# Graph attention block: masks kept untransposed, first stage in another order, later masks on VectorE

### What is the reference?

```python
h = jnp.maximum(_layernorm(x, axis=-1), 0.0)
hs, ht = layer_norm(h, g1, b1), layer_norm(h_target, g1, b1)
hs, ht = where(nodemask, hs, 0), where(nodemask, ht, 0)
q = (ht @ Wq + bq).reshape(T, H, HD) / sqrt(HD)
k = (hs @ Wk + bk).reshape(S, H, HD)
v = (hs @ Wv + bv).reshape(S, H, HD)
logits = jnp.einsum('thd,shd->hts', q, k)
logits = jnp.where(adj[None] != 0, logits, -1e30)
ctx = jnp.einsum('hts,shd->thd', softmax(logits), v).reshape(T, D)
ht = layer_norm(ht + where(nodemask, ctx @ Wo + bo, 0), g2, b2)
return x + ht + gelu(ht @ W1) @ W2
```

### What was edited?

The score matmul now takes the mask as it lies: four blocks of 128 x 128 of it are the weights, with the negative identity moving, ahead of the product of keys and queries in the same bank. All transposed masks, their turns and copies go. All 8 halves of each block's mask are made by VectorE in one operation each. Keys lie by source block, with heads in another order, so that one quarter of a placing serves two heads; the early scores wait for that quarter. The first stage is re-ordered on all engines; `prob` has 8 slots for 7; the feed-forward weights get their own room and are loaded in the first stage.

```diff
-SLOTS = 7
+SLOTS = 8
+MASK_DVE = [(0, 6), (1, 2), (1, 7), (2, 4), (3, 1), (4, 1), (4, 5), (5, 2)]
 # scores (TensorE)
-mm(score[n % 2][:, :], kT[0:ROWS + 1, h, m * P:(m + 1) * P], q_block(k)[0:ROWS + 1, h, :], True, False)
-mm(score[n % 2][:, :], nidentb[:, :], mask_T[:, k % 2, m, :], False, True).then_inc(score_ready, 1)
+for t in range(TT):
+    mm(score[n % 2][:, t * P:(t + 1) * P], mask_nat[:, k % 2, t, m * P:(m + 1) * P], nidentb[:, :],
+       t == 0, False, skip_group_check=True)
+last = mm(score[n % 2][:, :], kT[0:ROWS + 1, m // TT, h, m % TT * P:(m % TT + 1) * P],
+          q_block(k)[0:ROWS + 1, h, :], False, True, skip_group_check=True)
 # early_scores (TensorE)
-if e in (0, TT):
-    pe.wait_ge(k_placed[2 * half], PLACE)
-    pe.wait_ge(k_placed[2 * half + 1], PLACE)
+if u in (0, 2) and t == 0:
+    for c in (2 * half, 2 * half + 1):
+        if u == 0:
+            pe.wait_ge(k_first[c], FIRST)
+        else:
+            pe.wait_ge(k_placed[c], PLACE - FIRST)
 # steps (TensorE)
-if (r, s) in mt_at(k):
-    turn_later_mask(k + 1, mt_at(k)[r, s])
 # steps (ScalarE)
-if s in masks:
-    mask_op(*masks[s])
 # steps (VectorE)
-if (r, s) in mt_at(k):
-    mask_out(k + 1, mt_at(k)[r, s])
-if k + 1 < NTB and (r, j) in made_at(k):
-    make_mask(k + 1, TT + made_at(k).index((r, j)))
+if k + 1 < NTB and (r, j) in MASK_DVE:
+    make_mask(k + 1, MASK_DVE.index((r, j)))
 # SyncE, first stage
-load_adj(0, 5)
...
 place_k(0)
-load_adj(0, 6)
-place_k(1)
-load_adj(0, 7)
-place_k(2)
-place_k(3)
+for i in range(TT, PAIRS):
+    load_adj(0, i)
+for c in range(1, NTB):
+    place_k(c)
+sp.wait_ge(v_ready, NT // 2)
+for i, (dst, w) in enumerate(((w1, W1), (w2, W2))):
+    sp.dma_start(dst, w.rearrange("(c p) n -> p c n", p=P)).then_inc(w_in[i], 16)
 # TensorE, first stage
-for g in range(1, 4):
-    turn_rows(g + 1)
-    project(g)
-    values(g - 1)
-for i in range(2):
-    early_scores(0, i)
-project(4)
-values(3)
-done = 1
-for i in range(NT // 4, NT // 2):
-    turn_first_mask(i - NT // 4)
-    for i2 in range(2):
-        early_scores(done, i2)
-    done += 1
-    values(i)
-for e in range(done, RAMP):
-    for i in range(2):
-        early_scores(e, i)
-    turn_first_mask(e - 1)
-turn_first_mask(PAIRS - 1)
+project(1)
+turn_rows(2)
+values(0)
+turn_rows(3)
+project(2)
+values(1)
+turn_rows(4)
+project(3)
+values(2)
+project(4)
+for e in range(TT):
+    for i in range(2):
+        early_scores(e, i)
+    values(e + 3)
+values(7)
+for e in range(TT, RAMP):
+    for i in range(2):
+        early_scores(e, i)
 # ScalarE, first stage: 16 mask_op and 8 first_mask_out go; the table of Exp is loaded ahead of features(4)
 # VectorE, first stage: make_mask(0, 0..7) spread among the parts; target_stats(1), (2) moved ahead of low_parts(2)
```

More of the change, by code:

```diff
@@ L44, with head_of @@
 PLACE = 12 * 16
-ADJ_RING = 5
+FIRST = 3 * 16
 GROUPS = ("t0", 0, 1, 2, 3)
 SHIFT_STEP = 8
-MT_FIRST = {(4, 5): 0, (5, 1): 1, (5, 4): 2, (5, 11): 3, (5, 14): 4, (6, 1): 5, (6, 4): 6, (6, 11): 7}
-MT_LATER = {(0, 13): 0, (1, 11): 1, (1, 14): 2, (2, 5): 3, (5, 1): 4, (5, 4): 5, (5, 11): 6, (5, 14): 7}
 MEAN_AT = {(0, 1): 0, (0, 4): 1}
-CT_AT = {(1, 1): 0, (1, 4): 1}
-WO_AT = {(2, 1): 0, (2, 11): 1}
-QT_AT = {(3, 1): 0, (3, 4): 1}
+CT_AT = {(2, 1): 0, (2, 4): 1}
+WO_AT = {(2, 11): 0, (3, 1): 1}
+QT_AT = {(3, 5): 0, (3, 11): 1}
 QP_AT = {(4, 1): 0, (4, 11): 1}
-HT_AT = {(6, 1): 0, (6, 4): 1}
+HT_AT = {(7, 1): 0, (7, 4): 1}
 BF_AT = {(0, 4): 0}
[L64 to L67, removed]
+MASK_DVE = [(0, 6), (1, 2), (1, 7), (2, 4), (3, 1), (4, 1), (4, 5), (5, 2)]
+SUM_AT = [(0, 5), (0, 11), (1, 3), (1, 9)]
+NORM_AT = [(0, 4), (0, 7), (1, 3), (1, 6)]
 DVE_LO = (2, 6, 10, 14)
[L73 to L79, removed]
+def head_of(r):
+    return r % 2 * TT + r // 2
 def aux_job(u, s):
@@ L147, in adj_use, with masks_dve @@
     if k == 0:
[L148 to L162, removed]
+        return i, 1
+    return i % 2, 1 + (k - 1) * TT + i // 2 + 1
+def masks_dve(k, i):
+    return PAIRS * k + i + 1
 def gnn_kernel(nc, x, adj, nodemask, h_target, ln1_scale, ln1_bias, Wq, bq, Wk, bk, Wv, bv, Wo, bo,
@@ L271, in gnn_kernel @@
         vec_in, node_in, cols_ready, wk_in, wv_in, wq_in, wo_in = sem("vec_in"), sem("node_in"), sem("cols_ready"), sem("wk_in"), sem("wv_in"), sem("wq_in"), sem("wo_in")
-        adj_here = [sem(f"adj_here{i}") for i in range(ADJ_RING)]
-        k_placed, q_placed = [sem(f"k_placed{i}") for i in range(NTB)], [sem(f"q_placed{i}") for i in range(NTB)]
+        adj_here = [sem(f"adj_here{i}") for i in range(PAIRS)]
+        k_first, k_placed, q_placed = [sem(f"k_first{i}") for i in range(NTB)], [sem(f"k_placed{i}") for i in range(NTB)], [sem(f"q_placed{i}") for i in range(NTB)]
         ones_placed = sem("ones_placed")
@@ L317, in value_bank @@
         def value_bank(i):
-            return early[1][:, i % 2 * TB:(i % 2 + 1) * TB] if i < NT // 4 else (ctx, aux)[i % 2][:, :]
+            if i < 2:
+                return early[1][:, i * TB:(i + 1) * TB]
+            return (score if i < 4 else (ctx, aux))[i % 2][:, :]
         def raw_of(k):
@@ L326, in mask_ready, with masks_free @@
         def mask_ready(eng, k, h):
-            if h == 1:
-                eng.wait_ge(mask_dve, TT * (k + 1))
+            eng.wait_ge(mask_dve, masks_dve(k, h * TT + TT - 1))
+        def masks_free(eng, k):
+            if k == 1:
+                for c in range(NTB):
+                    eng.wait_ge(k_first[c], FIRST)
+                    eng.wait_ge(k_placed[c], PLACE - FIRST)
             else:
-                eng.wait_ge(mask_act, 2 * TT * (k + 1))
+                eng.wait_ge(score_ready, (k - 1) * H * STEPS)
         with nc.Block() as block:
@@ L341, in load_adj, with place, place_q @@
                     slot, use = adj_use(k, i)
[L342 to L348, removed]
+                    if k > 0:
+                        kk, ii = (k, i - 2) if i >= 2 else (k - 1, i + PAIRS - 2)
+                        sp.wait_ge(mask_dve, masks_dve(kk, ii))
                     sp.dma_start(adj_home(k, i), adj[k * TB + t * P:k * TB + (t + 1) * P, h * HALF:(h + 1) * HALF]).then_inc(
                         adj_here[slot], 16)
-                def place(dst, stage, terms, done):
+                def place(dst, stage, g, part, r, done):
+                    sp.dma_start(dst[r * HD:(r + 1) * HD, 2 * g:2 * g + 2, :].rearrange("p h t -> p (h t)"),
+                                 stage[g * HD:(g + 1) * HD, part, :, :].rearrange("p m t -> p (m t)")).then_inc(done, 16)
+                def place_q(k):
                     for g in range(TT):
[L355 to L360, removed]
+                        for r, part in enumerate((0, 1, 0)):
+                            place(q_block(k), q_stage, g, part, r, q_placed[k])
                 def place_k(c):
@@ L378, in _ @@
                 sp.dma_start(wkv[:, 1, :, :], Wv.rearrange("(c p) n -> p c n", p=P)).then_inc(wv_in, 16)
-                for i in range(ADJ_RING):
+                for i in range(TT):
                     load_adj(0, i)
                 sp.wait_ge(made, 1)
-                sp.dma_start(kT[SHIFT_ROW:SHIFT_ROW + 1, :, :].rearrange("o h s -> o (h s)"), ones16[:, :]).then_inc(ones_placed, 16)
+                sp.dma_start(kT[SHIFT_ROW:SHIFT_ROW + 1, :, :, :].rearrange("o c h t -> o (c h t)"), ones16[:, :]).then_inc(
+                    ones_placed, 16)
                 sp.wait_ge(kq_hi, DC)
@@ L469, in values @@
                     last.then_inc(v_ready, 1)
[L471 to L487, removed]
                 def early_scores(e, i):
@@ L837, in high_values @@
                     nc.scalar.activation(v_sb[:, 2 * i:2 * i + 2, :, 0:HD], bank, ACT.Copy).then_inc(v_hi, 1)
-                def first_mask_out(j):
-                    act.wait_ge(mT0_ready, j + 1)
-                    nc.scalar.activation(mask_T[:, 0, 2 * j:2 * j + 2, :].rearrange("p s t -> p (s t)"),
-                                         score[j % 2][:, :].bitcast(BF16), ACT.Copy).then_inc(mT0_act, 1)
-                def mask_op(k, o):
-                    i, step, half = o // 4, o % 4 // 2, o % 2
-                    part = slice(half * TB, (half + 1) * TB)
-                    dst = mask_half(k, i)[:, part]
-                    if step == 0:
-                        slot, use = adj_use(k, i)
-                        if half == 0:
-                            act.wait_ge(adj_here[slot], 16 * use)
-                        if k == 1 and o == 0:
-                            act.wait_ge(nT_masked, DC * NTB)
-                            for c in (2, 3):
-                                act.wait_ge(k_placed[c], PLACE)
-                        if k > 1 and o == 0:
-                            act.wait_ge(max_done, (k - 1) * H * PAIRS)
-                        nc.scalar.activation(dst, adj_home(k, i)[:, part], ACT.Square).then_inc(squared, 1)
-                    else:
-                        act.wait_ge(squared, 2 * (TT * k + i) + half + 1)
```

(85 more changed lines are left out.)

117 lines of the change are left out of this document (51 added, 66 removed).

### Where does the old version spend its time?

The page is one execution under the profiler, slowest core; times in us unless marked ns, Lnnn a source line. Parts: engine busy times, 40 slices in busy tenths (PEclk is TensorE's granted clock), DMA queues, the critical chain, the costliest instruction groups (busy, mean ns, idle before and its releaser), DMA issues.

```text
span 767.7 us, 17726 instructions
## 1 busy us (share of the span) xinstructions
PE 684.5 (89%) x6997; PEld 432.9 (56%) x7106; DVE 566.8 (74%) x969; ACT 488.9 (64%) x877; POOL 525.0 (68%) x505
## 2 busy tenths in 40 slices
PE   3684689999989899899998999999999898889998
PEld 2352545565555566565555665656556465447667
DVE  4623859887978878988888887987877896265651
ACT  3454557875668655767885576776556787676550
POOL 4430039986859887777997876789897899934430
PEclk9997989999999899999999999999999999999999
DMA  8165300110301000002110000130000003000001
GB/s 285 48 166 146 114 1 29 57 55 29 97 29 56 29 29 29 2 19 79 57 37 21 29 29 1 43 125 2 1 2 2 2 2 111 1 1 15 22 21 56
DMA packets 23858, 36.06 MB, mean 47 GB/s; under 512 B 2752, under 2 KB 19424, under 8 KB 23776
## 3 DMA queue, kind: packets, MB, share of 16 engines
q1 hardware_dynamic: 23776, 34.92, 14.8%
HBM read 26.49 MB, written 2.10 MB: 37 GB/s over the span
## 4 chain that ended last, share of the span: by engine, by line
PE 37%; POOL 8%; DVE 3%; ACT 2%; issue 2%; another core or an unknown queue 0%; DVEq 0%; ACTq 0%
PE score L420 15%; PE early L420 12%; PE ctx L420 6%; POOL prob_lo L1374 6%; PE aux L420 3%; DVE early L1172 1%; POOL mask_nat L1408 1%; ACT prob L873 1%; POOL mask_T L1414 1%; DVE prob_lo L1180 1%; PE aux L476 0%; ACT qT L1049 0%; DVE q_stage L1203 0%; ACT L873 0%
## 5 line engine op out<-in xcount | busy, mean ns | idle before, releaser
L1374 POOL TENSOR_TENSOR prob_lo<-prob 128x512 f16<-128x512 f32 x384 | 433.1, 1151 | 131.1 <-ACT prob L873 130.7
L873 ACT ACTIVATE prob<-score 128x512 f32<-128x512 f32 x512 | 304.9, 597 | 168.5 <-PE score L420 139.2
L420 PE MATMUL early<-kT,qT 96*128 96x512 f16 x512 | 194.9, 386 | 22.5 <-DMA kT<-mask_nat 9.8
L420 PE MATMUL score<-qT,kT 97*128 97x512 f16 x512 | 198.9, 388 | 10.7 <-ACT prob L873 9.2
L420 PE MATMUL ctx<-v_sb,prob 128*128 128x65 f16 x2048 | 194.1, 194 | 6.5 <-POOL prob_lo L1374 4.2
L420 PEld LDWEIGHTS ctx<-v_sb,prob 128*128 128x128 bf16 x2048 | 160.5, 98 | 68.3 <-ACT raw L895 12.7
L1172 DVE CUSTOM_DVE_ANT_0 early<-early,mask_nat,half_max 128x1024 f32<-128x1024 f32 x128 | 164.0, 1286 | 46.2 <-PE early L420 44.2
L420 PE MATMUL ctx<-v_sb,prob_lo 128*128 128x65 f16 x2048 | 192.9, 194 | 0.0
L1172 DVE CUSTOM_DVE_ANT_0 early<-early,mask_nat 128x1024 f32<-128x1024 f32 x128 | 156.9, 1230 | 42.4 <-PE early L420 36.0
L420 PEld LDWEIGHTS ctx<-v_sb,prob_lo 128*128 128x128 f16 x2048 | 144.9, 98 | 47.0 <-issue 6.2
L420 PE MATMUL score<-mask_T,nidentb 128*128 128x512 bf16 x403 | 156.0, 387 | 0.0
(11 more groups left out here) (165 smaller groups left out, 718.3 us busy)
## 6 DMA issues: line engine op xcount, KB each, us to landing
adj_in<-in_adj SPq DMA_DIRECT2D x28, 512.0 KB, 3.7
qT<-q_stage SPq DMA_DIRECT2D x48, 64.0 KB, 2.0
kT<-mask_nat SPq DMA_DIRECT2D x48, 64.0 KB, 2.1
raw<-in_x SPq DMA_DIRECT2D x4, 512.0 KB, 5.8
tgt<-in_L_gnn_h_target SPq DMA_DIRECT2D x4, 512.0 KB, 5.2
prob<-in_adj SPq DMA_DIRECT2D x4, 512.0 KB, 9.4
mask_nat<-in_L_gnn_W SPq DMA_DIRECT2D x2, 1024.0 KB, 6.3
mask_nat<-in_x SPq DMA_DIRECT2D x1, 2048.0 KB, 8.1
```

Of the source, the lines that this page charges most:

```text
L420: return nc.tensor.matmul(dst, w, m, start=start, stop=stop, **more)
L873: nc.scalar.activation(prob[:, n % SLOTS, :], score[n % 2][:, :], ACT.Exp).then_inc(exp_done, 1)
L1374: nc.gpsimd.tensor_tensor(prob_lo[:, n % SLOTS, :], prob[:, n % SLOTS, :], prob_hi(n % SLOTS), ALU.subtract).then_inc(lo_sem["pool"], 1)
```

### How long did it take before?

| | before |
|---|---|
| time, median of 3 runs | 769.35 us |
| the profiled execution: time / span | 769.7 / 767.7 us |
| TensorE busy | 684.5 us (89%) |
| VectorE busy | 566.8 us (74%) |
| GpSimd busy | 525.0 us (68%) |
| ScalarE busy | 488.9 us (64%) |
| granted TensorE clock, mean | 0.971 |

### Faster or slower?

The edit saved 4.0% of the run time.

The changed kernel takes 739.5 us (739.11 to 739.73), against 770.1 us for the kernel before in the same comparison: a ratio of 0.960 (0.957 to 0.963). The profiled execution has a span of 737.5 us, 30.2 us less than the 767.7 of before.

What follows compares the result with a forecast made beforehand. It took the start, held by SyncE's queue, and the steps, with TensorE nearly full and VectorE little less, as what matters: 769.4 - 14 (start) - 10 (steps) = about 745 us, range 733 to 758.

Steps and rivals of the forecast that it cites:

- the feed-forward end: End of the kernel, behind the steps: claimed to stay as it was, with no term in the sum.
- Start: Up to the first exponential: from 98.1 us to near 84 us, 14 us gained, with needed keys placed by about 75 us.
- What holds them is SyncE's queue: Start: the queue's placements, about 0.65 us each, the last 24 ending at 81.5 us, hold the last four maxima and first exponentials.
- Statistics and table load between the maxima and the first score: Start: these stood between and are moved ahead; maxima, shift and first score expected 8 to 10 us behind the keys.
- Steps: The steps, TensorE nearly full: 24 turns of 0.44 us go, 10.6 us of TensorE; counted as 10 us gained.
- Four mask blocks for one 512-column matmul, at no cost: Score matmuls in the steps: four 128-column blocks at 55 ns each cost the 0.22 us of the matmul they replace.
- ScalarE freed of masks, as a help to TensorE's score banks: Steps: ScalarE loses its masks, which delay exponentials and so TensorE's two score banks; no separate size given.
- VectorE about even: Steps: VectorE loses 24 copies (16.3 us) and gains 12 masks of 1.07 us (12.9 us).
- The way to 785 us: Steps: mask bursts on VectorE cost 36 us, start and turns gain 10 each; slower by over 0.5% had chance 0.04.

### Why the prediction came out right, and which of its terms missed

The main cause of the measured outcome, 770 to 739.5 us, is the re-ordered first stage: it brings the first exponential from 98.1 to 76.7 us, 21.4 of the 30.2 us by which the profiled span shrank. With four parts of the old order put back together, 12.2 of the 21.4 us are lost again. The second cause is the 24 turns of the mask, with their copies, that left the steps: putting them back alone costs 13 us.

- **745 us predicted, in a range of 733 to 758; 739.5 measured.** The two places named (start and turns) were the right ones, the feed-forward end did stay (100.9 us in both), and the gain was 5.5 us larger than the sum. That the steps came near their 10 us is partly luck, as told below.
- **Start: 14 us predicted, 21.4 measured. This is the mis-sized term.** The prediction kept the beginning of the placings at 37 us and only shortened what comes behind it, to 75 us for the keys of the second half. The length was right: from the first placement to the last one needed are 37.5 us (27.8 to 65.3, by the queue's pace of 36 placements in 23.75 us from 47.5), for 38 predicted. The beginning was not: it came 9.0 us earlier. By the traces TensorE projects the first queries at 18.8 us for 25.3, which is most of it. The order on VectorE adds to it: with the low halves of the queries alone put back to their old place, placing began 2.9 us later, the kernel took 744.7 us and the first exponential came 5.0 us later. Both moves were part of the re-ordering, and the sum had no term for them. The first exponential came 9.4 us behind the start of the last four maxima's scores, as predicted (8 to 10).
- **"What holds them is SyncE's queue": half right.** The queue held the kernel before, but not where the prediction had it: TensorE waited 9.8 us for placements ahead of its first pair of early scores, at 66.4 us. The last four pairs, at 85.4 us, followed its own projection, values and turns without a wait. In the changed kernel it waits for no placement at all. With the early scores made to wait for all 12 placements of each key block, not for 3, the kernel took 745.6 us and the first exponential came 3.5 us later, not by the 5.9 us of queue that nine placements take. And with the queries' low halves late, the queue itself stood still for 3.0 us, waiting for a projection. The start is one chain over VectorE, TensorE and the queue, and each limits a part.
- **Statistics and table load between the maxima and the first score: right.** With both alone put back there the kernel took 743.4 us, first exponential 4.4 us later.
- **Steps: 10 us predicted, 8.8 measured, but made up otherwise.** The turns were counted at 0.44 us each, 10.6 us; with them and their copies put back alone the kernel took 752.5 us, and the steps grew by 12.4 us to 572.3, which is 0.52 us a turn. That is 3.6 us more than the 568.7 of the kernel before, as a sum of both signs: by blocks 144.7, 143.9, 143.7 and 140.0 us, for 147.2, 144.2, 140.1 and 137.2 before. So other moved jobs gave some time and took more, and it is luck that this and the dearer turns nearly cancel to the predicted 10. The largest loss that a run shows is a new wait: the second norms of a finished block and VectorE's scale for them were moved so close together that ScalarE waited 2.5 us in each of three blocks, with the exponentials behind it. With the norms alone moved a few steps later the kernel took 734.0 us, 5.5 less, and the steps 555.1. The prediction had no term for it, since it read only the masks out of the new places in the steps.
- **The other moves inside the steps** are read from the traces, and no run took them apart. Two waits of the kernel before are gone (from 100 to 630 us: engine, line waited for, us in total, times, longest us):

```profile
PE aux L585 <- DVE q_stage L1203: 6.7, 3, 2.6
```

```profile
ACT mask_nat L860 <- DVE half_max L1172: 5.1, 2, 3.0
```

The first is TensorE's wait, three times, for rows of the finished block, whose turns now come a unit later; the second is ScalarE's, twice, for the maxima that must be done before it may write a mask. On the other side, the sixth unit of the second block became longer, with VectorE busy throughout, since the statistics and a mask now lie there, though it lost its turns. Before, then after (the unit's stretch and its us, then busy us and instructions of PE, PEld, DVE, ACT and POOL, the granted clock, DMA share, GB/s):

```profile
323.90:340.50 16.60, 16.43 (x173) 9.49 (x175) 13.66 (x22) 10.24 (x20) 11.73 (x11) 1.00 0.00 1
```

```profile
305.40:324.30 18.90, 15.88 (x234) 10.88 (x231) 18.76 (x30) 12.13 (x23) 15.75 (x14) 1.00 0.34 99
```

- **Four mask blocks for one 512-column matmul, at no cost: right.** Both take 0.22 us from start to start.
- **ScalarE freed of masks, as a help to TensorE's score banks: none shown.** With half of the later masks back on ScalarE the kernel took 739.6 us, the same. ScalarE waits most of all for scores (163.6 us from 100 to 630 us), so its own load sets little. The old places of these masks in the third and fourth block, with the wait above, were not put back.
- **VectorE about even: right in sum, not in place.** Its busy time in the steps is 466 us in both. The way to 785 us, in which masks in bursts hold up the maxima for 12 us a block, did not come: with half of the masks off VectorE, the first and the third block, which the clock left alone, take only 1.9 and 0.7 us less. But the full sixth unit is a small piece of it.
- The eighth slot was not in the sum: with only seven used the kernel took 741.2 us, 1.7 more.

What stays open is a part of the start. With four parts of it put back together (late statistics, whole placings, late queries, the first block's mask work) the first exponential came at 88.9 us and the kernel took 752.3 us. Of the 9.2 us to the 98.1 of before, 6.1 are the earlier beginning of the placings, and 3.1 have no place. The first block's mask work alone was worth 2.9 us of first exponential (743.7 us).

### What carries over to other kernels?

Where a first stage feeds a long steady one, look for the instruction that begins its longest serial chain (here the projection and the low halves of the queries, behind which 51 placements queue) and for what stands ahead of it on its own engine: with 2.6 us of other VectorE work put ahead of the low halves, the first exponential came 5 us later. A transpose whose result serves only as the moving side of an identity matmul can be dropped, by using the untransposed tile as weights: four blocks of 128 cost what one of 512 did, and the turn, its copy and their waits go. Moving masks between ScalarE and VectorE, which both wait for TensorE's scores much of the time, brought nothing here; but a small job put a few steps too near to its input holds up everything behind it on that engine, so look for waits that the kernel before did not have, and for a unit in which one engine is busy throughout.

### What did the runs show of the hardware that was not expected?

- The granted clock fell within one unit of the steady stage in some programs and not in others: the seventh unit of the second block, the one with the new wait, in which TensorE stands idle for 3.0 us. The changed kernel took 17.8 us for it at a granted clock of 1.00. With half of the later masks back on ScalarE it took 20.8 us at 0.84, with the same work of the unit:

```profile
324.30:342.10 17.80, 14.80 (x227) 10.90 (x228) 13.71 (x25) 13.26 (x26) 11.70 (x11) 1.00 0.01 2
```

```profile
321.90:342.70 20.80, 17.87 (x226) 12.73 (x227) 13.65 (x25) 13.26 (x25) 11.14 (x11) 0.84 0.01 2
```

In the unit ahead TensorE was busy for 15.9 of 18.9 us in both. With whole placings waited for, this unit took 20.9 us at 0.84, too, and with late statistics, with late queries or with the first block's mask work put back 19.4 us at 0.91. TensorE's longest wait in it was 2.0 us in both of the runs shown, and why the clock fell in one and not in the other stays open. A mean of 0.84 means that for part of the unit TensorE ran at the lower of its two levels, 1.2 for 2.4 GHz. So 1.6 to 3.1 us come and go there (as, between the kernels, in the second unit of the last block: 18.6 us at 1.00 before, 20.5 at 0.92 in the changed kernel, though with other jobs in it), and single effects of that size in the times above are read with the marks of the trace beside them. It also means that the 739.6 us with half of the masks on ScalarE hold some 3 us of this, and without it that placing might be the better one.
- A placement of 64 KB inside the chip's SBUF lands 2.0 to 2.1 us after its issue, but what counts in a series is its pace in the queue: 7.55 us for 12, 23.75 us for 36, 0.62 to 0.71 us each over the kernel before and all the runs, with no clear effect of the new layout, which makes each one a contiguous run of two heads.
